# Moving zero-row and stack loads among the expert steps, and DVE's last expert parts behind the first heads' maxima

**Trace summary.** How to read it: one execution, slowest core, us unless ns; L and a number is a source line. 1 busy time by engine, 2 the same in 40 slices (tenths; PEclk the granted TensorE clock), 3 DMA queues, 4 the chain that set the end, 5 groups by cost and what they waited for, 6 DMA issues and landing times.

```text
span 667.3 us, 15503 instructions
## 1 busy us (share of the span) xinstructions
PE 602.3 (90%) x4350; PEld 381.7 (57%) x4351; DVE 490.2 (73%) x1209; ACT 385.0 (58%) x785; POOL 380.4 (57%) x699
## 2 busy tenths in 40 slices
PE   3899996879999999969999999999999999999962
PEld 2685442769888888734446555455454454555431
DVE  5746644237788888798787887898888978988525
ACT  2674333322333333329787796886977969869841
POOL 5440775158888888833334464655654645546572
PEclk9999999789999999969999999999999999999977
DMA  8899999665222222102112323233132232330212
GB/s 258 293 302 300 297 336 365 132 112 154 64 63 71 70 64 63 49 32 66 41 49 76 94 72 97 71 99 97 38 115 83 72 95 76 100 97 10 91 42 89
DMA packets 61658, 78.34 MB, mean 117 GB/s; under 512 B 8850, under 2 KB 49714, under 8 KB 61618
## 3 DMA queue, kind: packets, MB, share of 16 engines
q1 hardware_dynamic: 58354, 68.92, 34.4%
q0 software_dynamic: 3264, 8.94, 4.1%
HBM read 44.59 MB, written 31.36 MB: 114 GB/s over the span
## 4 chain that ended last, share of the span: by engine, by line
PE 47%; POOL 19%; issue 12%; DVE 9%; DMA 6%; ACT 3%; SPq 2%; POOLq 1%; DVEq 1%; ACTq 0%
PE psum L1019 11%; PE psum L1004 9%; PE psum L984 8%; PE psum L1062 5%; POOL sorted_x L408 5%; POOL factor L673 4%; POOL ends L683 3%; PE psum L325 3%; PE psum L985 3%; DVE mx L1164 3%; POOL factor L677 3%; DMA XN<-in_x 2%; PE psum L1044 2%; ACT region L1108 2%; PE psum L1033 2%
## 5 line engine op out<-in xcount | busy, mean ns | idle before, releaser
L1108 ACT ACTIVATE region<-psum,scales 128x512 f32<-128x512 f32 (+1 forms) x384 | 220.7, 616 | 66.5 <-PE psum L1004 63.4
L1164 DVE TENSOR_REDUCE mx<-psum 128x1 f32<-128x512 f32 (+3 forms) x512 | 223.2, 482 | 44.9 <-PE psum L985 40.2
L1267 POOL TENSOR_SCALAR_AFFINE_SELECT region<-region 128x384 f32<-128x384 f32 x128 | 68.3, 533 | 158.8 <-ACT region L1108 158.4
L984 PE MATMUL psum<-work 96*128 96x512 f16 (+3 forms) x512 | 142.9, 307 | 6.4 <-DVE mx L1164 5.9
L1004 PE MATMUL psum<-work 98*128 98x512 f16 (+3 forms) x512 | 132.3, 301 | 0.0
L1019 PE MATMUL psum<-region,v_aug 128*32 128x512 f32 (+3 forms) x1024 | 96.2, 449 | 10.7 <-issue 4.5
L985 PE MATMUL psum<-mask_b,ident_b 128*128 128x128 bf16 x512 | 100.7, 223 | 0.0
L1004 PEld LDWEIGHTS psum<-work 98*128 98x128 f16 x512 | 44.6, 97 | 67.7 <-ACT region L1108 57.5
L726 PE MATMUL psum<-region,ends 128*128 x312 | 74.5, 382 | 0.6 <-issue 0.3
L755 ACT ACTIVATE ends<-ends 128x256 f32<-128x256 f32 x39 | 16.3, 417 | 99.4 <-POOL ends L685 99.4
L984 PEld LDWEIGHTS psum<-work 96*128 96x128 f16 x512 | 50.5, 99 | 31.9 <-DVE mx L1164 13.5
(11 more groups left out here) (142 smaller groups left out, 999.4 us busy)
## 6 DMA issues: line engine op xcount, KB each, us to landing
region<-in_w SPq DMA_DIRECT2D x16, 512.0 KB, 7.5
split_qk<-work SPq DMA_DIRECT2D x32, 256.0 KB, 8.8
work<-split_qk SPq DMA_DIRECT2D x128, 64.0 KB, 2.3
sorted_x<-ends SPq DMA_DIRECT2D x10, 514.0 KB, 6.8
sorted_g<-ends SPq DMA_DIRECT2D x39, 128.0 KB, 1.7
ends<-sorted_x SPq DMA_DIRECT2D x35, 128.5 KB, 2.1
v_all<-work SPq DMA_DIRECT2D x8, 512.0 KB, 6.2
work<-split_qk SPq DMA_DIRECT2D x32, 128.0 KB, 2.4
```

The source lines that it names most:

```text
L984: t_.matmul(psum[:, bank, col:col + n], q_stack[0:M_ROW, h, i * P:n], k_stack[0:M_ROW, h, 0:n], start=True, stop=False)
L1108: a.activation(probs[:, slot, c * T:c * T + n], psum[:, EXP_BANK + c, 0:n], ACT.Exp, scale=scales[:, 2:3]).then_inc(exp_done, 1)
L1164: last = v.tensor_reduce(mx[:, i, h:h + 1], psum[:, MAX_BANK + c, col:col + (i + 1) * P], axis=AX_X, op=ALU.max)
L1267: g_.affine_select(out=three, in_=three, compare_op=ALU.is_ge, fill=0.0, base=0, pattern=[[0, 3], [1, P]], channel_multiplier=-1)
```

**Old kernel.**

| what | value |
|---|---|
| time, median of 3 | 665.62 us (664.31 to 667.99) |
| the profiled execution | 669.07 us, span 667.3 us |
| PE busy | 602.3 us (90%) |
| DVE busy | 490.2 us (73%) |
| ACT busy | 385.0 us (58%) |
| GpSimd (POOL) busy | 380.4 us (57%) |
| mean granted TensorE clock | 0.969 |

**Computes.**

```python
xn = layernorm(x)
# attention
q, k, v = split(xn @ w_qkv)                      # 16 heads of 16
p = softmax(causal(q @ k.T / 4))
s = layernorm((p @ v) @ w_proj + b_proj + xn) * ln_gamma + ln_beta
# experts, top 1 of 8
probs = softmax(xn @ gate_w.T); e = argmax(probs); top = max(probs) / (max(probs) + 1e-8)
y = (gelu(xn @ w1[e]) @ w2[e]) * top
g = silu(layernorm(y) * ffn_gamma + ffn_beta)
out = x + s * g
```

**Change tried.** The zero rows go out one DMA per step in steps 2 to 7 (the row of constants with the first), and SyncE no longer waits for them; PE waits for them ahead of attention. The stacks of the first sequence are loaded in steps 36 to 39 instead of 3 to 6, and its v in step 40 instead of 7. On DVE, the parts of the steps behind the last tile are taken apart: the statistics of tile 38 and the gate of tile 35 come ahead of the first maxima; after the maxima of head 0 comes the normalising of tile 37, after head 1 that of tile 38 and the gate of tile 36, after head 2 the gate of tile 37, after head 3 the gate of tile 38. The split of the maxima of the first four heads now comes ahead of that last part.

```diff
+    STACK_STEP = MT - AHEAD
@@ sync, step
             if known == 2:
                 env["work_emptied"](sp)
-                env["load_unit"](sp)
-            if known is not None and known - 3 in range(env["NG"]):
-                env["load_stack"](sp, 0, known - 3)
-            if known == 7:
+            if known is not None and known - 2 in range(6):
+                env["load_unit"](sp, known - 2)
+            if known is not None and known - STACK_STEP in range(env["NG"]):
+                env["load_stack"](sp, 0, known - STACK_STEP)
+            if known == STACK_STEP + env["NG"]:
                 env["load_v"](sp, 0)
@@ vector (statistics, normalise and gate are the parts of step, now functions)
         turns(dve, step)
-        last_steps(step, 0, 1)
+        statistics(tile(MT - 1))
+        gate(tile(MT - 4))
 
         def last_step(t):
 
-            if 1 + t < LAST:
-                last_steps(step, 1 + t, 2 + t)
+            if t == 0:
+                normalise(tile(MT - 2))
+            if t == 1:
+                normalise(tile(MT - 1))
+                gate(tile(MT - 3))
+            if t == 2:
+                gate(tile(MT - 2))
+            if t == 3:
+                gate(tile(MT - 1))
@@
-    def load_unit(sp):
+    def load_unit(sp, n):
...
-        sp.dma_start(k_stack[M_ROW:M_ROW + 2], all_heads(unit)).then_inc(unit_loaded, 16)
-        for stack in (q_stack, k_stack):
-            for row in range(KROWS, M_ROW, 16):
-                sp.dma_start(stack[row:row + 16], all_heads(no_row)).then_inc(unit_loaded, 16)
-        sp.wait_ge(unit_loaded, 16 * 7)
+        if n == 0:
+            sp.dma_start(k_stack[M_ROW:M_ROW + 2], all_heads(unit)).then_inc(unit_loaded, 16)
+        stack, row = (q_stack, k_stack)[n % 2], KROWS + 16 * (n // 2)
+        sp.dma_start(stack[row:row + 16], all_heads(no_row)).then_inc(unit_loaded, 16)
@@ tensor, ahead of attention
             pe.wait_ge(rows_loaded, ROWS_LOADED)
+            pe.wait_ge(unit_loaded, 16 * 7)
             bodies(pe, body)
@@ vector, attention
+                    if cur and t % 4 == 3:
+                        split_maxima(b, t // 4)
                     if cur and not prev:
                         experts_last_step(t)
-                    if cur and t % 4 == 3:
-                        split_maxima(b, t // 4)
```

More of the change, by code:

```diff
@@ L774, in step @@
             if has(known, -1):
[L775 to L782, removed]
+                statistics(p + -1)
             if known is None or FIRST_BIAS <= known < FIRST_BIAS + NT:
@@ L785, in step @@
             if has(known, -2):
[L786 to L790, removed]
-            if has(known, -LAST):
[L792 to L795, removed]
+                normalise(p + -2)
@@ new lines, in step, with statistics @@
+            if has(known, -LAST):
+                gate(p + -LAST)
+        def statistics(u):
+            dve.wait_ge(y_ready, u.n + 1)
+            bank = psum[:, Y_BANK + u.s % 2, 0:D]
+            at_least(dve, normed, u.n - 1)
+            v.bn_stats(y_stats[:, u.s % 2], bank).then_inc(stats_made, 1)
+            v.tensor_copy(ys[:, u.s % 2], bank).then_inc(y_done, 1)
+            wait_alone(dve, stats_made, u.n + 1, consts_made, 3)
+            v.bn_aggr(y_mv[:, u.s % 2], y_stats[:, u.s % 2]).then_inc(moments_made, 1)
@@ new lines, in normalise, with gate @@
+        def normalise(u):
+            dve.wait_ge(factor_steps, FACTOR_STEPS * (u.n + 1))
+            at_least(dve, rows_out[u.s], 16 * u.i)
+            v.tensor_scalar(zs[:, u.s], ys[:, u.s % 2], y_mv[:, u.s % 2, 0:1], factor[:, u.s % 2:u.s % 2 + 1],
+                            ALU.subtract, ALU.mult).then_inc(normed, 1)
+        def gate(u):
+            dve.wait_ge(tanh_done, u.n + 1)
+            v.scalar_tensor_tensor(out=zs[:, u.s], in0=th[:, u.s % 2], scalar=1.0, in1=zs[:, u.s],
+                                   op0=ALU.add, op1=ALU.mult).then_inc(gate_done, 1)
@@ L797, in vector, with tile @@
+        def tile(u):
+            return Pos(*divmod(u, RING))
         turns(dve, step)
-        last_steps(step, 0, 1)
+        statistics(tile(MT - 1))
+        gate(tile(MT - 4))
         def last_step(t):
-            if 1 + t < LAST:
-                last_steps(step, 1 + t, 2 + t)
+            if t == 0:
[7 more added lines that the diff above has]
+                gate(tile(MT - 1))
```

**Predicted.** The prediction took PE, starved by SyncE's queue, as bound at the start of the expert steps and DVE during the first heads' maxima; 4.4 + 1.5 - 0.3 = 5.6 us off 665.6 gave 660.0 us, range 657.0 to 663.8.

**Outcome.** The kernel now needs 0.86% less time.

The kernel after takes 660.59 us (median of 7 runs, 659.86 to 662.10) against 665.62 us (median of 7, 664.27 to 670.68): ratio 0.9914, 95% interval 0.9887 to 0.994. The profiled execution of the kernel after took 660.79 us, its span is 659.0 us. That of the kernel before was one of the longer ones (669.07 us, 3.4 us above its median), so the two spans, 8.3 us apart, can't be taken for the gain. Marks inside them can.

The account below looks back on a forecast made before the run.

Parts of the forecast that it names:

- The wait for rows at the start: Start of expert steps: SyncE's queue starves PE; one zero transfer per step and no stack loads between recover 4.4 us.
- the normal pace: Start of expert steps: tile transposes read as 4.2 us apart in the kernel before (128.03 to 136.43, two steps).
- the mis-sized term: Expert steps: a row load queues behind a zero transfer in several steps, priced at a 0.3 us loss.
- DVE's order at the turn: First heads' maxima: DVE's 0.93 and 0.58 us waits for the last two tiles' factors go, 1.5 us gained.
- The first stack: Turn to attention: loaded a few steps ahead of use, landing 2.4 us after issue in the median; counted as nothing.
- the strongest danger: Turn to attention: first stack landing after 11.3 us holds PE some 6 us; with late row loads, end near 669.

**Why the prediction was right in its sum, and which terms were off.**

**The outcome and its main cause.** The kernel became 5.0 us faster (665.62 to 660.59 us). The main cause lies at the start of the expert steps: the row loads no longer stand behind all six transfers of zero rows and SyncE's wait for them to land. The row load of tile 6 went from 141.82 us to 125.75 us in the trace, PE's wait of 3.48 us for it is gone and so is the slow step behind it (5.44 us before, mostly at the clock's lower level, and 3.74 us after), and the last tile and the first matmul of attention come 4.3 and 4.4 us earlier. The forecast had been 5.6 us off, to 660.0 us, with a range of 657.0 to 663.8 us, and the time fell inside.

**The wait for rows at the start: right in cause, off in two sizes that offset each other.** The prediction gave 4.4 us for the removed stall and 0.3 us for what zero transfers (DMAs that write 16 zero rows of the stacks each) in the row loads' queue would cost. The lead at tile 7 is 5.2 us (149.28 to 144.07), as the steps ahead of it now come 3.73 us apart and not at the 4.2 us that the prediction had read from the kernel before and taken for the normal pace. Those steps were slow while the very thing that it priced at 0.3 us was under way: all six zero transfers were out, and two of the steps' w2 weight loads waited 0.28 and 0.50 us. Then 2.0 us go again by tile 11 (lead 3.2 us), in four steps with one zero transfer each. This is the mis-sized term: 2.0 us instead of 0.3, and about 2.4 us if the four steps (17.37 us) are held against the pace of 3.73 us. Its mechanism was also another than foreseen. PE does not wait for late rows in those steps; its weight load ahead of the w2 matmuls stands still four times, 2.1 us in all, with no releaser in the profile, in the steps in which a zero transfer goes out. Behind tile 11 another 1.2 us of lead comes back up to the last tile: between 176 and 185 us the kernel before has three waits of PE for ScalarE's copies (0.27, 0.43 and 0.35 us) that the kernel after does not have there. Why is not known, and it was in no term of the prediction. The net is 4.3 us beside the 4.1 us (4.4 less 0.3) of the forecast. A sum that fits was here partly luck.

**DVE's order at the turn: the waits went as forecast, and more was found there, but less of it reached the end.** The prediction took 0.93 and 0.58 us of waiting for the factors off, 1.5 us. Both waits are gone, and DVE's stretch from the last statistics to the split of the maxima is 2.06 us shorter: 1.5 us of waits, 0.4 us of the last gate, which moved behind the split and is still done, and a rest of 0.1 us. At the first store of the output the lead is 5.5 us, some 1.2 us more than the one with which attention began (4.4 us). So of the 2.06 us some 0.9 us do not arrive, and the forecast's 1.5 us stand beside 1.2 us. 0.4 us of that would be the gate. The rest fits TensorE's clock: the granted clock fell to its lower level at about 282 us, just after two windows of 2 us with PE busy 0.94 and 0.98 us, and it stayed there for some 13.7 us, against some 10 us before, so that the 512-column matmul of the first exponent scores took 0.63 us and not 0.38. That the clock takes the remaining half microsecond fits the two traces and was not isolated. The page "TensorE: Matmul & The Clock Gate" of the Trainium skill, Part 1, says that the gate follows how busy the array has been lately. The trace agrees as far as that goes: in both kernels the clock falls after PE's waits for DVE (2.80 and 1.95 us before the change, 1.06 and 0.97 us after it) and is back at its upper level only after windows with PE busy for the full 2.00 us.

**The first stack: rightly counted as nothing.** The prediction saw the strongest danger in stacks (q and k of four heads each) loaded just ahead of their use: a landing after 11.3 us, the longest of the trace, and an end near 669 us. That 11.3 us was misread. It belongs to a transfer of another kind, the write of q and k from the same buffer to DRAM (2.5 to 11.3 us); no stack load of the kernel before took over 3.8 us. The median of 2.4 us is near that of the stack loads alone (2.3 to 2.4 us), so the sum does not change. After the change the first stack's last transfer was issued 4.5 us ahead of PE's first use and landed 3.2 us later, so 1.3 us were to spare and PE did not wait. Nor did PE wait for rows behind a zero transfer. The four stacks are now on the DMA engines at the turn (share 0.41 to 0.77 in windows of 2 us from 278 to 290 us, where the kernel before had 0.22 at most in the same stretch of its work), which held nothing up that the trace shows.

**The last 2.6 us of the profiled difference are not counted as a gain.** The spans differ by 8.3 us and the medians by 5.0 us. Behind the seventh store of the output the profiled execution before had a granted clock of 0.62 in its last matmuls and the one after 1.00. Up to that store the lead is 5.6 us. The profiled execution before was 3.4 us above its median, so these 2.6 us may be peculiar to it; no other execution of either kernel was profiled to show that, and the 0.6 us between 5.6 and 5.0 us are not located.

**What stays open.** Whether removing SyncE's wait alone would have been enough: the six zero transfers would still have held the queue until 135.39 us and kept the DMA engines busy until about 141.8 us, with tile 6 wanted at about 140 us. Whether spreading the zero rows with the stacks still in steps 3 to 6 would have given the same is open too; neither was tried. Also open is what holds PE's w2 weight load in the steps with a zero transfer: PE reads the tile's expert number there into a register. Up to the transposes of the last tile there are two such waits in the kernel before and five in the kernel after, all of them in steps that zero transfers overlap, and the steps free of zero transfers have none. But some loads under a zero transfer did not wait, and no run took the transfers away.

**What to carry to other kernels.**

Look in the list of the engine that issues the DMAs for a wait that has no user soon: here the zero rows were needed 140 us later, and waiting for them on SyncE starved the matmuls through the row loads behind it. Move such a wait to the engine that needs the data, and put independent work of a busy engine between a result that another engine makes and its use. Count a gain at several marks along the trace and not only at the place of the change: here 5.2 us at the stall became 4.4 us at the turn, and 2.6 us of the difference between the two spans lie behind the seventh store, where the change touches nothing. Before a stretch is taken for the normal pace, look whether the thing that is to be moved was already slowing it: here 4.2 us per step was read, and 3.73 us was the pace without zero transfers. Ask for the landing times of the very line that makes a transfer, as a list by buffer mixes kinds.

**What the runs showed of the hardware.**

- A zero transfer of 16 partition rows takes the DMA engines long for what it moves: with six in a row their busy share was 0.89 at 98 GB/s (130 to 132 us of the kernel before), and with one in each step 0.71 at 125 GB/s, where the kernel before, loading stacks at the same tiles, had 0.52 at 159 GB/s.
- In the steps with one zero transfer each PE's weight load stood still 0.5 us per step (2.1 us in four) with no releaser in the profile, and two steps of the kernel before with its six under way had 0.28 and 0.50 us.
- Shorter waits of PE did not keep its clock up: with waits of 1.06 and 0.97 us between heads the clock still fell, and earlier after the start of attention (at about 282 us, 4.3 us behind its first matmul) than with waits of 2.80 and 1.95 us (at about 288 us, 6 us behind it).
